# Gate and up tiles at the head of each scan state, and three element-wise products on GpSimd, in a Mamba and FFN layer

## What was changed

TensorE's sequence is interleaved by state: the tiles due in state `n` come first, then the transposes of `y` (states 2 and 3), the input projections (4 and 6), the transposes of the normalised rows (6) and single tiles of the down product. Ten of a unit's 16 tiles run in states 8 to 15, six in the first states of the next unit; VectorE and ScalarE take a tile one state after its slot. Tiles have two banks of PSUM instead of three, the down product one instead of two, and the transposes of `y` share one bank with all the projections. GpSimd makes the gate of z, delta and the gate of y; for that ScalarE first maps the tanh of z to 0.5 + 0.5 tanh.

```diff
-TILE_SLOT = tuple(7 + k * 9 // HT for k in range(HT))
-TILE_BANK = (0, 1, 2)
-DOWN_BANK = (1, 3)
-TURN_BANK = (2, 0)
-ROWS_BANK = 3
+TILE_SLOT = (8, 9, 10, 11, 11, 12, 13, 14, 14, 15, 16, 16, 17, 18, 19, 20)
+DOWN_SLOT = ((12, 13, 13, 14, 14, 15, 16, 16, 17, 17, 18, 18, 19, 20, 21, 22),
+             (23, 23, 23, 23, 23, 23, 24, 24, 24, 24, 25, 25, 25, 26, 26, 26))
+TILE_BANK = (0, 1)
+DOWN_BANK = 2
+TURN_BANK = 3
...
+        def due(slots, u, n, inside):
+
+            now = [(u - 1, k) for k, s in enumerate(slots) if s == n and (inside or 0 <= u - 1 < UNITS)]
+            return now + [(u - 2, k) for k, s in enumerate(slots) if s == n + NST and (inside or 0 <= u - 2 < UNITS)]
...
+            def down(w, t, tile):
+
+                pe.wait_ge(gu_ready, HT * w + tile + 1)
+                if tile == 0:
+
+                    wait(pe, out_ready, 2 * w + t)
+                mm = nc.tensor.matmul(ps[DOWN_BANK][:], gu[:, tile, t * P:(t + 1) * P], wd[:, tile, :],
...
+            def feed(v, tile):
+
+                if tile == 0:
+
                     pe.wait_ge(xlow_ready, 2 * (v + 1))
...
-                elif tile > 2:
-                    pe.wait_ge(gu_ready, HT * v + tile - 2)
+
+                wait(pe, gu_ready, HT * v + tile - 1)
...
+                for n in range(NST):
+                    for v, tile in due(TILE_SLOT, u, n, inside):
+                        if not inside and v == 0 and tile == 0:
+                            pe.wait_ge(high_made, HT)
+                        feed(v, tile)
+                    if turns and n in (2, 3):
+                        transpose_y(u - 1, n - 2)
+                    if prepares and n in (4, 6):
+                        project_in(u + 1, (n - 4) // 2, turns)
+                    if turns and n == 6:
+                        transpose_norm(u - 1, 0)
+                        transpose_norm(u - 1, 1)
+                    if prepares and n == 9:
                         project_x(u + 1)
-                    if prepares and tile in (5, 7):
-                        project_dt(u + 1, (tile - 5) // 2)
+                    if prepares and n in (11, 12):
+                        project_dt(u + 1, n - 11)
+                    for t in range(TT):
+                        for w, tile in due(DOWN_SLOT[t], u, n, inside):
+                            if not inside and w == 0 and t == 0 and tile == 0:
+                                pe.wait_ge(wd_loaded, 16 * PAIRS)
+                            down(w, t, tile)
...
+                act.wait_ge(zth_ready, 2 * u + 1)
+                nc.scalar.activation(tmp[:], tmp[:], ACT.Copy, scale=0.5, bias=0.5).then_inc(zth_ready, 1)
...
+            def silu_z(u):
+
+                pool.wait_ge(zth_ready, 2 * (u + 1))
+                nc.gpsimd.tensor_tensor(gate[:], gate[:], tmp[:], ALU.mult).then_inc(zgate_ready, 1)
+
+            def step_u(u, h):
+
+                pool.wait_ge(soft_step, 2 * (u + 1))
+                nc.gpsimd.tensor_tensor(delta[h][:], delta[h][:], tmp[:], ALU.add).then_inc(delta_ready, 1)
+
+            def gate_y(u, h):
+
+                pool.wait_ge(added, u + 1)
+                pool.wait_ge(zgate_ready, u + 1)
+                nc.gpsimd.tensor_tensor(gate[:], acc[h][:], gate[:], ALU.mult).then_inc(yg_ready, 1)
...
+                    if prepares and n == 14:
+                        step_u(u + 1, 1 - h)
                     if scans:
                         scale(u, h, b, n)
...
+                    if scans and n == 9:
+                        silu_z(u)
...
+                if scans:
+                    gate_y(u, h)
```

More of the change, by code:

```diff
@@ L216, in stages @@
             return scans, prepares, turns, downs
+        def due(slots, u, n, inside):
+            now = [(u - 1, k) for k, s in enumerate(slots) if s == n and (inside or 0 <= u - 1 < UNITS)]
+            return now + [(u - 2, k) for k, s in enumerate(slots) if s == n + NST and (inside or 0 <= u - 2 < UNITS)]
         def in_bank(u, i):
-            return 2 if isinstance(u, int) and u == 0 and i == 1 else 1
+            return 2 if isinstance(u, int) and u == 0 and i == 1 else TURN_BANK
         def dt_bank(u, i):
-            return 0 if isinstance(u, int) and u == 0 and i == 1 else ROWS_BANK
+            return 0 if isinstance(u, int) and u == 0 and i == 1 else TURN_BANK
         @block.sync
@@ L353, in unit @@
                             load_x2(1, 1)
-                    if jp == 4 and downs:
+                    if jp == PAIRS - 2 and downs:
                         store_out(u - 2, h)
@@ L367, in _, with project_in @@
         def _(pe):
-            def project_in(u, i):
+            def project_in(u, i, turns):
                 pe.wait_ge(ctx_loaded, 16 * (u + 1))
-                wait(pe, conv_step, 2 * (TAPS - 1) * u + (TAPS - 1) * i)
-                if i == 0 and (not isinstance(u, int) or u >= 3):
-                    pe.wait_ge(out_ready, 2 * (u - 3) + 1)
+                if i == 1:
+                    wait(pe, conv_step, 2 * (TAPS - 1) * u + TAPS - 1 if not isinstance(u, int) or u > 0 else 0)
+                elif turns:
+                    pe.wait_ge(x2_ready, 2 * (u - 1))
+                else:
+                    wait(pe, dt_read, 2 * u)
                 bank = ps[in_bank(u, i)]
@@ L386, in project_x @@
                 pe.wait_ge(u_ready, u + 1)
-                wait(pe, dt_read, 2 * u)
-                if not isinstance(u, int) or u >= 3:
-                    pe.wait_ge(out_ready, 2 * (u - 2))
                 for et in range(ET):
-                    mm = nc.tensor.matmul(ps[ROWS_BANK][0:RANK + 2 * NST, 0:L], wx[:, et, :], u2[:, et, :],
+                    mm = nc.tensor.matmul(ps[TURN_BANK][0:RANK + 2 * NST, 0:L], wx[:, et, :], u2[:, et, :],
                                           start=(et == 0), stop=(et == ET - 1))
@@ L400, in project_dt @@
                 pe.wait_ge(xdbl_ready, u + 1)
-                wait(pe, dt_read, 2 * u + i)
+                if i == 1 and not (isinstance(u, int) and u == 0):
+                    pe.wait_ge(dt_read, 2 * u + 1)
                 bank = ps[dt_bank(u, i)]
@@ L408, in project_dt @@
                 mm.then_inc(dt_done, 1)
[L410 to L441, removed]
@@ L443, in feed, with transpose_y @@
-            def feed(v, tile, prepares):
+            def transpose_y(v, t):
+                if t == 0:
+                    pe.wait_ge(yg_ready, v + 1)
+                    pe.wait_ge(dt_read, min(2 * (v + 2), 2 * UNITS) if isinstance(v, int) else 2 * (v + 2))
+                else:
+                    pe.wait_ge(x2_ready, 2 * v + 1)
+                for et in range(ET):
+                    mm = nc.tensor.transpose(ps[TURN_BANK][:, et * P:(et + 1) * P],
+                                             gate[:, et, t * P:(t + 1) * P], ident[:])
+                mm.then_inc(yt_done, 1)
@@ new lines, in transpose_norm @@
+            def transpose_norm(v, t):
+                pe.wait_ge(xh_ready, 2 * v + t + 1)
+                wait(pe, gu_ready, HT * (v - 1) + HT - 1 + t if not isinstance(v, int) or v > 0 else 0)
+                for k in range(DT):
+                    mm = nc.tensor.transpose(ps[TILE_BANK[t]][:, k * P:(k + 1) * P], rows[:, t, k * P:(k + 1) * P],
+                                             ident[:])
+                mm.then_inc(xht_done, 1)
+            def down(w, t, tile):
[3 more added lines that the diff above has]
+                mm = nc.tensor.matmul(ps[DOWN_BANK][:], gu[:, tile, t * P:(t + 1) * P], wd[:, tile, :],
+                                      start=(tile == 0), stop=(tile == HT - 1))
+                if t == 1 or tile == HT - 1:
+                    mm.then_inc(down_done, 1)
@@ L445, in feed @@
+            def feed(v, tile):
                 if tile == 0:
                     pe.wait_ge(xlow_ready, 2 * (v + 1))
[L448 to L453, removed]
-                elif tile > 2:
-                    pe.wait_ge(gu_ready, HT * v + tile - 2)
+                wait(pe, gu_ready, HT * v + tile - 1)
                 pe.wait_ge(wlow_loaded[tile % LOWS], 16 * (HT // LOWS * v + tile // LOWS + 1))
-                bank = ps[TILE_BANK[tile % 3]]
+                bank = ps[TILE_BANK[tile % 2]]
@@ L468, in _ @@
             pe.wait_ge(small_loaded, 16 * 8)
-            project_in(0, 0)
-            project_in(0, 1)
+            project_in(0, 0, False)
+            project_in(0, 1, False)
             project_x(0)
@@ L478, in unit @@
                 _, prepares, turns, downs = stages(u, inside)
[L479 to L501, removed]
-                        project_x(u + 1)
-                    if prepares and tile in (5, 7):
-                        project_dt(u + 1, (tile - 5) // 2)
+                for n in range(NST):
[11 more added lines that the diff above has]
+                    if prepares and n == 9:
+                        project_x(u + 1)
+                    if prepares and n in (11, 12):
[5 more added lines that the diff above has]
+                            down(w, t, tile)
```

(115 more changed lines are left out.)

13 lines of the change are left out of this document (3 added, 10 removed).

## The computation

```python
x = in_proj_w @ hidden                      # 256 -> 512 channels, from the context
u = silu(causal_conv4(x) + conv_b)
dt_lo, Bm, Cm = split(x_proj_w @ u)         # 16, 16, 16 rows
delta = softplus(dt_proj_w @ dt_lo + dt_proj_b)
for t in range(512):                        # for each of 16 states n
    state = state * exp(delta_t * A) + (delta_t * u_t) * B_t
    y_t = sum_n(state * C_t)
y = (y + D * u) * silu(z)                   # z = layernorm(x)
x = x + y.T
h = layernorm(x)
x = x + (silu(h @ w_gate.T) * (h @ w_up.T)) @ w_down.T
```

## The kernel as it stood

| | before |
|---|---|
| median of 3 runs | 1004.9 us (1002.23 to 1005.84) |
| profiled execution | 1008.06 us, span 1006.2 us |
| PE busy | 740.8 us (74%) |
| DVE busy | 761.1 us (76%) |
| ACT busy | 441.6 us (44%) |
| POOL busy | 587.5 us (58%) |
| mean granted clock of TensorE | 0.87 of full speed |

### One profiled run, no edit

How to read it: one execution, slowest core, us unless ns; L and a number is a source line. 1 busy time by engine, 2 the same in 40 slices (tenths; PEclk the granted TensorE clock), 3 DMA queues, 4 the chain that set the end, 5 groups by cost and what they waited for, 6 DMA issues and landing times.

```text
span 1006.2 us, 12468 instructions
## 1 busy us (share of the span) xinstructions
PE 740.8 (74%) x3968; PEld 571.3 (57%) x3968; DVE 761.1 (76%) x1051; ACT 441.6 (44%) x1004; POOL 587.5 (58%) x350
## 2 busy tenths in 40 slices
PE   2301201797789897797689887798689898999998
PEld 1201101787358754686359844687359855974983
DVE  2489989887978698787988787877988798882220
ACT  2575634554345643554355633554355634431110
POOL 1656797555855677456865587446865588671000
PEclk9555555898989898998998998989999998999999
DMA  6585594477327843388327843478327845880520
GB/s 247 189 311 148 167 293 114 116 240 238 96 57 205 264 150 83 108 245 254 96 54 213 264 134 85 131 224 258 89 59 214 261 129 114 264 250 14 180 80 21
DMA packets 59795, 167.49 MB, mean 166 GB/s; under 512 B 6976, under 2 KB 7360, under 8 KB 59728
## 3 DMA queue, kind: packets, MB, share of 16 engines
q1 hardware_dynamic: 33808, 72.28, 21.7%
q10 hardware_dynamic: 17856, 65.02, 18.6%
q0 software_dynamic: 8064, 29.36, 15.6%
HBM read 124.43 MB, written 12.85 MB: 136 GB/s over the span
## 4 chain that ended last, share of the span: by engine, by line
DVE 37%; PE 30%; issue 15%; ACT 10%; POOL 3%; DMA 2%; ACTq 2%; DVEq 1%; SPq 1%; POOLq 0%
PE ps L464 15%; PE ps L438 11%; DVE st L902 10%; DVE st L883 6%; DVE st L897 6%; PE ps L380 3%; DVE gu L955 2%; ACTq L628 2%; DVE gu L949 2%; ACT ps_da L608 1%; DVE ps L839 1%; DVE gate L910 1%; ACT gu L633 1%; POOL st L751 1%; DVE u L847 1%
## 5 line engine op out<-in xcount | busy, mean ns | idle before, releaser
L751 POOL TENSOR_TENSOR st<-st,crow 128x1024 f32<-128x1024 f32 x128 | 324.7, 2546 | 278.0 <-DVE st L902 140.8
L464 PE MATMUL ps<-xhigh,whigh 128*128 128x256 f32 x1024 | 306.4, 299 | 64.0 <-DVE gu L955 28.4
L608 ACT ACTIVATE ps_da<-delta,decay 128x255 f32<-128x255 f32 (+1 forms) x512 | 221.6, 468 | 223.2 <-DVE st L902 129.5
L464 PE MATMUL ps<-xlow,whigh 128*128 128x256 f32 x1024 | 301.1, 294 | 0.0
L464 PE MATMUL ps<-xhigh,wlow 128*128 128x256 f32 x1024 | 301.0, 294 | 0.0
L464 PEld LDWEIGHTS ps<-xhigh,whigh 128*128 128x128 f32 x1024 | 206.8, 202 | 75.8 <-issue 33.6
L438 PE MATMUL ps<-wd,gu 128*128 128x512 f32 x512 | 231.6, 608 | 5.5 <-DVE gu L955 5.5
L464 PEld LDWEIGHTS ps<-xlow,whigh 128*128 128x128 f32 x1024 | 207.0, 202 | 0.0
L464 PEld LDWEIGHTS ps<-xhigh,wlow 128*128 128x128 f32 x1024 | 206.0, 201 | 0.0
L902 DVE TENSOR_TENSOR_SCAN st<-ps_da,carry,st 128x256 f32<-128x256 f32 x256 | 174.6, 733 | 6.5 <-ACT ps_da L608 3.4
L438 PEld LDWEIGHTS ps<-wd,gu 128*128 128x128 f32 x512 | 99.6, 197 | 122.4 <-issue 114.4
(11 more groups left out here) (73 smaller groups left out, 557.5 us busy)
## 6 DMA issues: line engine op xcount, KB each, us to landing
wlow<-low_parts ACTq DMA_DIRECT2D x124, 512.0 KB, 4.7
acc<-st POOLq DMA_DIRECT2D x56, 512.0 KB, 5.8
brow<-bc_rows SPq DMA_DIRECT2D x64, 256.0 KB, 4.2
crow<-bc_rows SPq DMA_DIRECT2D x64, 256.0 KB, 3.4
gu<-in_w_gu SPq DMA_DIRECT2D x10, 512.0 KB, 5.6
low_parts<-gu SPq DMA_DIRECT2D x10, 512.0 KB, 4.5
xch<-in_x SPq DMA_DIRECT2D x4, 1024.0 KB, 11.8
wd<-in_w_down SPq DMA_DIRECT2D x8, 512.0 KB, 5.4
```

The costliest lines, as they stand in the source:

```text
L464: mm = nc.tensor.matmul(bank[:, i * L:(i + 1) * L], weights, data[:, k, :], start=(k == 0 and m == 0), stop=(k == DT - 1 and m == 2))
L608: a = nc.scalar.activation(ps_da[i][:, e, 1 - h:], delta[h][:, et, 1 - h:], ACT.Exp, scale=decay[:, et, n:n + 1])
L751: nc.gpsimd.tensor_tensor(s[:], s[:], crow[n // 2 % 2][:, n % 2:n % 2 + 1, :].broadcast_to([P, ET, L]), ALU.mult).then_inc(scaled, 1)
```

## On the chip

The edit saved 4.5% of the run time.

The changed kernel takes 959.04 us (median of 4 runs, 956.84 to 960.05) beside 1004.69 us before (4 runs, 1002.23 to 1005.84): a ratio of 0.9546, 95% interval 0.9521 to 0.9571, or 45.7 us less. That is 12 us above the 947 us that were predicted and inside the range of 908 to 992 us.

A forecast was written before the change was run, and what follows sets the result against it. It took a hand-over between TensorE and VectorE, not one engine, as the bound. 7 us of moved products and 4 us of idle time bring a unit from 110.6 to about 100 us, about 58 us over six units: 947 us, range 908 to 992.

The forecast's parts named there:

- The forecast of 58 us: Six units with tiles, less in the first and last: a unit falls from 110.6 to about 100 us, about 58 us.
- with the 7 us a unit falls: VectorE, each unit: three products moved to GpSimd, 55.6 us in all, take 7 us off a unit.
- 4 of the 14 us of idle time come off: VectorE's idle time ahead of the tiles' first multiplication, about 14 us per unit: spreading tiles and down products removes 4 us.
- The end stays near its length: The end, where only TensorE works: length nearly unchanged, since the 46.3 and 27.5 us of tiles and down product remain.
- about the same sum: At the end: tiles and down products remaining from the unit before differ a little but add up to about as much.
- The way to a slower kernel: Two banks, TensorE and VectorE in lockstep, GpSimd delaying state buffers: unit about 112 us, about 1015 us; slower chance 0.10.

## Afterwards

### Why the prediction was right in direction and range, and wrong in its terms

- **The direction and the range held, the sum partly by luck.** Forecast were 947 us within 908 to 992 us; measured were 959.04 us, 45.7 us less than before. The forecast of 58 us came from 11 us less in a unit in full swing: 7 us from three products moved off VectorE, and 4 us from less waiting of VectorE. The five units 2 to 6 did get shorter, from 111.4 to 104.2 us each, but not by these two terms. The start, 10 us shorter, had no term; unit 1, the first with tiles, got 21.8 us shorter, and the end, which was to keep its length, grew by 20.0 us. These errors partly cancelled.

- **The main cause is TensorE's new order, and in it the tiles that run on into the next unit.** With the new order and the products back on VectorE the kernel took 957.2 us. The kernel before, with only two waits at its start left out as in the change (see below), took 993.9 us. The order, with its banks and the shifted steps of the other engines, is thus worth 36.7 us. With all else as changed, but all 16 tiles of a unit kept in its states 8 to 15, the kernel took 1015.9 us. Pressed into 8 states instead of 13, the tiles made VectorE wait 119.6 us for them in units 2 to 6 instead of 66.0 us, and TensorE's idle time there rose from 80.6 to 108.2 us. So the spread is needed for the gain; that it would be enough under the old order was not tried.

- **The failed step: "with the 7 us a unit falls".** The 7 us that the three products took from VectorE in each unit were put on the path in full. They were worth nothing that the runs resolve: 957.2 us with the products on VectorE, 959.0 us with them on GpSimd, with an interval of some 5 us. Of 29.0 us of products in units 2 to 6, VectorE's busy time fell by 11.6 us only: other work of VectorE took longer once GpSimd had the products (the product delta times u 23.8 us instead of 10.3 us). And the 11.6 us came back as 11.1 us of idle time. Unit 4 shows where: with the gates of y and z on VectorE, in states 1 and 10, it still waited 0.57 and 1.99 us for the next tile; without them it waited 1.43 and 2.94 us. Under the old order the move alone was worth some 3 us (1000.2 us): VectorE's busy time fell by 29.7 us in these units and its idle time rose by 24.6 us. The share of VectorE's busy time, 76%, said nothing about where in the unit its time counts. In state 6 it counts: 20.4 us of work added there cost 23 us.

- **The other step, "4 of the 14 us of idle time come off", took the wrong wait and was too small.** The 14 us were VectorE's wait ahead of the tiles over the whole kernel, divided by 8 units; 33.1 of the 111.8 us fall behind the last scan, and in units 2 to 6 it is 12.3 us per unit. By the order alone this wait fell by 1.9 us per unit, and with the products moved as well it rose by 0.9 us. What VectorE lost by the order was mainly another wait, 20.3 us in the five units ahead of the low part of the normalised rows; all its idle time fell by 4.8 us per unit. The order as a whole took 7.1 us off each of these units (556.9 to 521.4 us for the five).

- **TensorE's side of the same 35.5 us has a term that the sum lacked.** TensorE's idle time fell by 13.5 us (95.3 to 81.8) and its busy time by 22.1 us (461.6 to 439.6), for the same matmuls, at a granted clock of 0.94 instead of 0.91. Its two levels are 1.2 and 2.4 GHz; a mean of 0.91 is, as an estimate from these two, 18% of the time on the lower one, idle time included. In unit 4 of the changed kernel TensorE works 72 of 76 us at full clock while tiles run. In states 5 and 6, between the tiles, it was idle for 8.7 us, and the next eight matmuls ran at a granted 0.56, close to the lower level. The Trainium skill, "TensorE: Matmul & The Clock Gate", section "HAM oscillation — how this bites in real kernels", describes this pattern for waits on DMA: the wait throttles the clock, and the next group of matmuls starts cold. These rows agree with it, for a wait on VectorE. That the order gained the 35.5 us is shown by the run; how much of the busy time is the clock's is read from the rows, and no run held the clock fixed.

- **9.5 us were overlooked in the diff.** Two waits at the very start are gone in the changed kernel: unit 0's second input projection no longer waits for the first convolution, and its second delta projection no longer for ScalarE's reading of the first. Left out alone, on the kernel before, they made it 993.9 us instead of 1003.4 us. So the 45.7 us are about 9.5 us of start and 36 us of order.

- **"The end stays near its length" was wrong, and unit 1 made up for it.** From VectorE's last scan to the end it takes 104.2 us before and 124.2 us after. Six tiles of each unit run a unit later, so that more tiles are left when the scans are over: TensorE is busy 98.5 us there before and 118.4 us after. The same shift takes six tiles out of unit 1, which is 21.8 us shorter. The prediction took the work left over for about the same sum.

- **The way to a slower kernel came true, in its numbers, for the packed tiles.** It had two banks, TensorE and VectorE in lockstep, a unit of about 112 us and 1015 us in all. With the tiles kept in states 8 to 15 a unit took 113.4 us and the kernel 1015.9 us. The two engines pace each other in the changed kernel too: with a third of the tiles' matmuls left out, the five units shrink by 33.4 of the 77 us taken out. But the rows do not show two banks instead of three as the cost: TensorE's wait for VectorE's product of an earlier tile was 20.7 us in these units before and is 18.2 us after. No run put the third bank back.

### What to carry to other kernels

Where two engines pass work back and forth in turns, find for each stretch which of the two waits, and price a relief only where the relieved engine is the one waited for: 29 us of products moved off an engine were worth nothing here, and 20 us put on the same engine in another state cost 23 us. Spreading the matrix work over more of the other engine's steps, even across the border of a unit, paid here in TensorE's idle time and in its busy time; work that is moved past a border turns up again at the end, here as 20 us. Read a large diff for small waits at its edges too; two of them were a fifth of this gain.

### What the runs showed that was not expected

Moving work to GpSimd lengthens what stays on VectorE. The product delta times u has two inputs in SBUF. In unit 0 of the changed kernel it started at 44.33 us, when GpSimd's product before it had ended (44.30 us), and took 1.23 us; in the other units it took 3.3 or 5.7 us. At 531.90 us it started 0.39 us after a pair of GpSimd's products (VectorE's and GpSimd's timelines):

```profile
531.51 4.97 POOL L747 TENSOR_TENSOR st<-st,crow 128x1024 f32<-128x1024 f32 x2
```

```profile
531.90 5.68 DVE L879 SCALAR_TENSOR_TENSOR ps_du<-delta,u 128x1024 f32<-128x1024 f32 x1 [0.16 <-POOL delta L779]
```

It ended at 537.58 us, 1.1 us after GpSimd's pair (536.48 us): it looks as if it ran only when both were done. The product into the state, with one input in PSUM and one in SBUF and as many elements, took 1.19 to 1.23 us in all its 128 executions. The Trainium skill, "SBUF — State Buffer", section "SBUF: two separate sides", says that an operation of VectorE with two SBUF inputs and one of GpSimd that reads SBUF take a shared pair of ports as an exclusive lock: the one that starts first has it for its whole instruction, and the other is blocked. These rows agree with it; that VectorE waited through two products in a row goes beyond what that section says.

The size of the change in TensorE's busy time was the other surprise: in the kernel with the tiles kept in their unit, TensorE is busy 18.6 us longer in five units than with the tiles spread, for the same matmuls, at a granted clock of 0.90 instead of 0.95.
